# Preparation and node tables in one block, ranks inside tiles in the keys' iterations, base look-ups in the last round of node tiles

## What was changed

The two blocks become one (`prepare`), so that one barrier is gone. Loads are split and ordered anew: nodes by tiles, the q weights early, k and v later. All one-hot codes and counts are made ahead of the first tile, from destinations split once by arithmetic into a high and a low digit in bfloat16. ScalarE does all the centring, for q, k and v in turn. The transposed node rows have two buffers and the node and query transposes a PSUM bank each. The scan is in round 0. The bases are split into a high and a low bfloat16 part in rounds 1 and 2, and all ten groups of look-ups are in round 9, each as two bfloat16 matmuls, with the turned one-hots in one PSUM bank instead of two. The comparison inside tiles leaves the node stage: each supertile of the keys makes four of them on VectorE, with its own load of destination rows, and adds them to the looked-up bases there; the places of the sums are computed between keys and values. The first two loads of edge features and the clearing of their tiles are in the first block.

```diff
 class Ranks:
-    LOOKUPS = [NONE] * 6 + [((0,), (1,), ()), ((2,), (3,), (4,)), ((5,), (6,), ()), ((7,), (8,), (9,))]
-    IN_TILE = [NONE] * 6 + [((0,), (1,), ()), ((2,), (3,), (4,)), ((5,), (6,), ()), ((7,), (8,), (9,))]
+    def split_destinations(self, dve):
...
+        link(dve.tensor_scalar(high, dst, 1.0 / self.LOW, -0.5 * (self.LOW - 1) / self.LOW, ALU.mult, ALU.add))
+        link(dve.tensor_scalar(high, high, self.ROUNDING, None, ALU.add))
+        link(dve.tensor_scalar(high, high, -self.ROUNDING, None, ALU.add))
+        link(dve.tensor_copy(self.high_b[:, :], high))
+        link(dve.scalar_tensor_tensor(out=self.low_b[:, :], in0=high, scalar=-float(self.LOW), in1=dst, op0=ALU.mult, op1=ALU.add))
     def one_hots(self, dve, g):
...
+        for to, of, width in ((self.high, self.high_b, self.HIGH), (self.low, self.low_b, self.LOW)):
+            dve.tensor_tensor(to[:, tiles, :], of[:, tiles].unsqueeze(2).to_broadcast([P, self.BANK, width]),
+                              self.count[:, 0:width].unsqueeze(1).to_broadcast([P, self.BANK, width]), ALU.is_equal)\
+               .then_inc(self.one_hots_ready, 1)
+    def base_rest(self, dve):
+        dve.wait_ge(self.hi_ready, 1)
...
+        dve.scalar_tensor_tensor(out=self.base_lo[:, :, :].rearrange(flat), in0=self.base[:, 0:self.LOW * EDGE_TILES],
+                                 scalar=self.start[:, 0:1], in1=self.base_hi[:, :, :].rearrange(flat),
+                                 op0=ALU.add, op1=ALU.subtract).then_inc(self.lo_ready, 1)
     def copy_counts(self, act, g):
-        act.activation(self.counts[:, :, self.group(g)].rearrange("h l t -> h t l"),
-                       self.pB[g % 2][0:self.HIGH, :].rearrange("h (t l) -> h t l", l=self.LOW), ACT.Copy).then_inc(self.counts_ready, 1)
+        act.activation(self.counts[:, :, self.group(g)],
+                       self.pC[g % 2][0:self.HIGH, :].rearrange("h (t l) -> h l t", l=self.LOW), ACT.Copy).then_inc(self.counts_ready, 1)
     def turn(self, pe, k):
-        if k >= 2:
-            pe.wait_ge(self.turn_ready, k - 1)
+        if k:
+            pe.wait_ge(self.turn_ready, k)
         for t in range(self.TURN):
-            mm = pe.matmul(self.pB[k % 2][0:self.HIGH, t * EDGE_ROWS:(t + 1) * EDGE_ROWS],
+            mm = pe.matmul(self.pT[0:self.HIGH, t * EDGE_ROWS:(t + 1) * EDGE_ROWS],
     def look_up(self, pe, g):
         for k in range(first, first + self.TURNS):
+            pe.wait_ge(self.turn_ready, k + 1)
             if k + 1 < self.GROUPS * self.TURNS:
                 self.turn(pe, k + 1)
-            pe.wait_ge(self.turn_ready, k + 1)
             for t in range(self.TURN):
-                pe.matmul(self.pL[0:EDGE_ROWS, at * self.LOW:(at + 1) * self.LOW], self.turned[k % 2][:, t, :],
-                          base[:, :, k * self.TURN + t], start=True, stop=True).then_inc(self.looked, 1)
+                pe.matmul(to, self.turned[k % 2][:, t, :], self.base_hi[:, :, k * self.TURN + t], start=True, stop=False)
+                mm = pe.matmul(to, self.turned[k % 2][:, t, :], self.base_lo[:, :, k * self.TURN + t], start=False, stop=True)
+            mm.then_inc(self.looked, 1)
+def prepare(nc, w, keep, dram):
+        EARLY = 4
+        LOOKUPS = [()] * (T - 1) + [tuple(range(Ranks.GROUPS))]
+        ZERO_AT = (5, 7)
         def _(sp):
+            for n in range(2):
+                load_x(n)
+            load_w1("q")
+            for n in range(2, EARLY):
+                load_x(n)
+            sp.wait_ge(rows_ready, 2)
+            for half in range(2):
+                sp.dma_start(dram.dst_rows[half * HALF:(half + 1) * HALF, :], rows[:, half, 1, :]).then_inc(rows_stored, 16)
+            load_w1("k")
+            for n in range(EARLY, T):
+                load_x(n)
+            load_w1("v")
         def _(act):
+            for g in range(EARLY):
+                ranks.copy_counts(act, g)
+            act.wait_ge(small_in, 7 * 16)
+            centre("q")
+            roots(0)
+            for g in range(EARLY, Ranks.GROUPS):
+                ranks.copy_counts(act, g)
+            copy_hT(0)
+            centre("k")
+            roots(1)
+            centre("v")
+            for n in range(T):
+                squares(n)
+                for g in LOOKUPS[n]:
...
+                        ranks.copy_turned(act, k)
+                if n + 1 < T:
+                    copy_hT(n + 1)
+                copy_qT(n)
+                if n == 1:
+                    ranks.base_rounded(act)
         def _(dve):
+            take_indices()
+            ranks.split_destinations(dve)
+            for g in range(EARLY):
+                ranks.one_hots(dve, g)
+            statistics(0)
+            for g in range(EARLY, Ranks.GROUPS):
+                ranks.one_hots(dve, g)
+            scales(0)
             normalise(0)
+            split_rest("q")
+            statistics(1)
             split_h(0)
+            split_rest("k")
+            split_edge_rest("k")
+            scales(1)
...
+                if n == 0:
+                    ranks.scan(dve)
+                if n == 1:
+                    ranks.take_start(dve)
+                if n == 2:
+                    ranks.base_rest(dve)
+                for g in LOOKUPS[n]:
...
+                    ranks.pick(dve, g)
         def _(pe):
             for n in range(T):
+                first_layer(n, "k")
+                if n == 1:
                     ranks.add_totals(pe)
+                for g in LOOKUPS[n]:
                     ranks.look_up(pe, g)
                 if n + 1 < T:
                     turn_h(n + 1)
+                if n == 0:
+                    pe.wait_ge(rows_taken, 1)
+                first_layer(n, "v")
+                turn_query(n)
 def edges(nc, w, keep, late, dram):
-                    each_of("v", load_drow, at(2))
+                    each(load_drow, at(2))
-            for s in range(2):
-                load_ef(0, s, "k")
+            def rank(i, s, net, t):
...
+                dve.scalar_tensor_tensor(out=equal[s][:, t, :], in0=drow[s][:, t, :], scalar=dcol[s][:, t:t + 1], in1=earlier[:, :],
+                                         op0=ALU.is_equal, op1=ALU.mult, accum_out=rank_of[s][:, t:t + 1]).then_inc(in_ranked, 1)
+            def places(i, s, net):
...
+                dve.tensor_copy(keep.in_rank[:, tiles], rank_of[s][:, :]).then_inc(ranks_ready, 1)
+                dve.tensor_tensor(keep.place_i[0:EDGE_ROWS, tiles], keep.found[0:EDGE_ROWS, tiles], rank_of[s][0:EDGE_ROWS, :], ALU.add)\
+                   .then_inc(places_ready, SUPER)
+                if net == "k":
+                    sp.wait_ge(places_ready, SUPER * (2 * i + s + 1))
+                place_sums()
                 link(dve.memset(apart, NEG))
```

More of the change, by code:

```diff
@@ L546, in node_tables @@
[L546 to L558 removed]
+                at = ((k - first) * self.TURN + t) * self.LOW
+                to = self.pL[0:EDGE_ROWS, at:at + self.LOW]
+                pe.matmul(to, self.turned[k % 2][:, t, :], self.base_hi[:, :, k * self.TURN + t], start=True, stop=False)
+                mm = pe.matmul(to, self.turned[k % 2][:, t, :], self.base_lo[:, :, k * self.TURN + t], start=False, stop=True)
@@ L573, in node_tables @@
         q_row = [m.sb(f"q_row{b}", [R, Q_W]) for b in range(2)]
-        q_bias = m.sb("q_bias", [R, D])
-        pT = m.ps("pT")
-        pF = {net: m.ps(f"pF_{net}") for net in "kvq"}
-        pQ = m.ps("pQ")
-        ranks = Ranks(m, keep, dram)
-        zero = m.sb("zero", [P, SUM_W // 2])
-        zero_ready = m.sem("zero_ready")
-        zeroed = m.sem("zeroed")
-        w2_loaded = m.sem("w2_loaded")
-        own = m.sem("dve_own")
+        q_bias = first
+        zero = m.sb("zero", [P, SUM_W // 2])
+        pH = m.ps("pH")
+        pN = m.ps("pN")
+        pF = {n: m.ps(f"pF_{n}") for n in nets}
+        pQ = m.ps("pQ")
+        pR = m.ps("pR")
+        pL = m.ps("pL")
+        ranks = Ranks(m, keep, [pR, pQ], pL)
+        room, room_b = ranks.room[0], ranks.room[1][:, :].bitcast(F32)
+        whole = {n: of.rearrange("p (r f) -> p r f", r=KC) for n, of in
+                 (("q", room[:, 0:KC * D]), ("k", room[:, KC * D:2 * KC * D]), ("v", room_b[:, 0:KC * D]))}
+        whole_e = {"v": room[:, 2 * KC * D:2 * KC * D + D], "k": room_b[:, KC * D:KC * D + D]}
+        rows_i = q_norm[0:HALF, 0:4 * EDGE_ROWS].bitcast(I32).rearrange("t (h i p) -> t h i p", h=2, i=2)
+        rows = ranks.picked[0:HALF, :, :].rearrange("t b l -> t (b l)").rearrange("t (h i p) -> t h i p", h=2, i=2)
+        pad_i = first[0:HALF, 0:2 * P].bitcast(I32).rearrange("t (h p) -> t h p", h=2)
+        x_in = [m.sem(f"x_in{n}") for n in range(T)]
+        w1_in = {n: m.sem(f"w1_in_{n}") for n in nets}
+        w2_in = m.sem("w2_in")
+        small_in = m.sem("small_in")
+        idx_in = m.sem("idx_in")
+        consts = m.sem("consts")
+        pool_own = m.sem("pool_own")
+        own = m.sem("own")
+        rows_ready = m.sem("rows_ready")
```

(129 more changed lines are left out.)

666 lines of the change are left out of this document (282 added, 384 removed).

## The program it belongs to

```python
def _mlp(x, W1, b1, g, be, W2, b2):
    hdn = x @ W1 + b1
    hdn = _ln(hdn) * g + be
    hdn = jax.nn.relu(hdn)
    return hdn @ W2 + b2

src, dst = (edge_index[0], edge_index[1])
kv_in = jnp.concatenate([h[src], edge_feat], axis=-1)      # h = layernorm(x)
k = _mlp(kv_in, hk_W1, ...).reshape(-1, NH, HEAD)
v = _mlp(kv_in, hv_W1, ...).reshape(-1, NH, HEAD)
q = _mlp(h, hq_W1, ...).reshape(-1, NH, HEAD)
logits = jnp.sum(q[dst] * k, axis=-1) / np.float32(np.sqrt(HEAD))
mx = jax.ops.segment_max(logits, dst, num_segments=N)
ex = jnp.exp(logits - mx[dst])
den = jax.ops.segment_sum(ex, dst, num_segments=N)
alpha = ex / den[dst]
out = jax.ops.segment_sum(alpha[..., None] * v, dst, num_segments=N).reshape(N, OUT)
```

## Where the time went without the edit

| | |
|---|---|
| median of three runs | 2148.91 us (2143.18 to 2152.24) |
| the profiled execution | 2157.74 us, span 2156.0 us |
| TensorE busy in the span | 1890.1 us (88%) |
| VectorE, ScalarE, GpSimd busy | 1427.7, 1158.7, 1209.5 us |
| mean granted TensorE clock | 0.934 |
| DMA | 306.09 MB, 142 GB/s |

### Profiler output for the unedited kernel

One profiled execution on the slowest core, in us unless ns is written; L12 is line 12 of the kernel. 1 busy time (PEld: TensorE's weight loads), 2 busy tenths in 40 slices (PEclk: granted clock), 3 DMA queues, 4 the chain that ended last, 5 costly groups with the idle time before them and its releaser, 6 DMA issues. The chain is left out here.

```text
span 2156.0 us, 35503 instructions
## 1 busy us (share of the span) xinstructions
PE 1890.1 (88%) x8866; PEld 1455.7 (68%) x8866; DVE 1427.7 (66%) x3316; ACT 1158.7 (54%) x2207; POOL 1209.5 (56%) x1098
## 2 busy tenths in 40 slices
PE   0678994999999999999799999999999999478592
PEld 0456663788888888888358888788887878335361
DVE  3767554677777777777567777777777777257422
ACT  2342222666666666668246677676666666234220
POOL 0000112677777777777228788788887786433121
PEclk9987785999999999999899999999999999789697
DMA  5422333755555655655447777777777778545133
GB/s 145 152 75 84 90 102 91 227 170 153 176 172 152 173 175 152 173 176 157 152 109 133 146 150 144 131 144 146 147 146 150 140 137 200 108 139 171 49 118 120
DMA packets 207414, 306.09 MB, mean 142 GB/s; under 512 B 60207, under 2 KB 117775, under 8 KB 206963
## 3 DMA queue, kind: packets, MB, share of 16 engines
q0 software_dynamic: 77840, 194.90, 38.8%
q1 hardware_dynamic: 126003, 105.52, 17.3%
q10 hardware_dynamic: 3504, 4.88, 0.7%
HBM read 217.83 MB, written 86.89 MB: 141 GB/s over the span
## 5 line engine op out<-in xcount | busy, mean ns | idle before, releaser
L1620 PE MATMUL edges_pL<-edges_w_hi,edges_hid_hi 128*128 128x512 f32 x1280 | 529.2, 413 | 7.0 <-DVE edges_hid_lo L1410 6.9
L1622 PE MATMUL edges_pL<-edges_w_hi,edges_hid_lo 128*128 128x512 f32 x1280 | 508.2, 397 | 0.0
L1621 PE MATMUL edges_pL<-edges_w_lo,edges_hid_hi 128*128 128x512 f32 x1280 | 507.1, 396 | 0.0
L1178 POOL DMA_INDIRECT sums<-edges_wide,edges_out_at x160 | 271.6, 1697 | 78.7 <-issue 36.5
L1620 PEld LDWEIGHTS edges_pL<-edges_w_hi,edges_hid_hi 128*128 128x128 f32 x1280 | 241.6, 189 | 58.3 <-DVE edges_hid_lo L1410 9.4
L1622 PEld LDWEIGHTS edges_pL<-edges_w_hi,edges_hid_lo 128*128 128x128 f32 x1280 | 241.8, 189 | 58.1
L1621 PEld LDWEIGHTS edges_pL<-edges_w_lo,edges_hid_hi 128*128 128x128 f32 x1280 | 243.0, 190 | 47.9
L1410 DVE TENSOR_TENSOR edges_hid_lo<-edges_hid,edges_hid_hi 128x1024 fp32r<-128x1024 f32 x160 | 196.0, 1225 | 102.8 <-ACT edges_hid_hi L1263 102.1
L1381 DVE TENSOR_TENSOR edges_first<-edges_pF,edges_table 128x512 f32<-128x512 f32 x320 | 218.5, 683 | 30.8 <-PE edges_pF L1592 12.3
L1233 ACT ACTIVATE edges_square<-edges_first 128x512 bf16<-128x512 f32 x320 | 199.3, 623 | 52.1 <-DVE edges_first L1381 51.0
L1144 POOL DMA_INDIRECT edges_table<-first_layer_k,edges_src_at x160 | 187.4, 1171 | 69.6 <-issue 54.2
(11 more groups left out here) (393 smaller groups left out, 3603.6 us busy)
## 6 DMA issues: line engine op xcount, KB each, us to landing
edges_ef<-in_edge_attr SPq DMA_DIRECT2D x80, 250.0 KB
tokens<-edges_weighted SPq DMA_DIRECT2D x40, 260.0 KB
node_drow<-dst_rows POOLq DMA_DIRECT2D x40, 256.0 KB, 3.6
edges_drow<-dst_rows SPq DMA_DIRECT2D x40, 256.0 KB, 6.8
sums<-node_zero SPq DMA_DIRECT2D x2, 2992.0 KB
outp_sums<-sums SPq DMA_DIRECT2D x20, 265.6 KB
expert_out<-ffn_y SPq DMA_DIRECT2D x17, 256.0 KB
late_room<-in_L_ffn_W SPq DMA_DIRECT2D x8, 512.0 KB, 12.0
```

The lines of the kernel that those rows point to most:

```text
L1178: pool.indirect_dma_start(out=dram.sums[t % SUM_TABLES], out_offset=where, in_=sum_out[:, t, :], in_offset=None, compute_op=ALU.add).then_ ...
L1620: pe.matmul(pL[t % 2][:, :], hi, w2_hi[:, c, :], start=(c == 0), stop=False)
L1621: pe.matmul(pL[t % 2][:, :], hi, w2_lo[:, c, :], start=False, stop=False)
L1622: mm = pe.matmul(pL[t % 2][:, :], lo, w2_hi[:, c, :], start=False, stop=(c == KC - 1))
```

## On the chip

Change in run time: -3.3%.

The changed kernel takes 2078.6 us (median of four runs, 2078.01 to 2080.95) against 2150.57 us for the kernel before in the same comparison; the ratio is 0.9672, 95% interval 0.9645 to 0.9699. That is 3.3%, or about 70 us, faster. The profiled span fell from 2156.0 to 2076.4 us. Those 79.6 us are a few more than the timed runs give, because the profiled execution of the kernel before (2157.74 us) lies above all its timed runs. The kernel before scatters more than the others: its executions in all comparisons lie between 2138.35 and 2158.1 us, those of the changed kernel within 3 us. So a difference between its one trace and another trace can be off by several us.

What follows compares the result with a forecast made beforehand. The prediction took the kernel, where the change acts, to be a chain on TensorE that begins late; its terms -10 - 15 - 7 - 8 + 4 = -36 us gave 2113 us, range 2085 to 2143.

Steps and rivals of the forecast that it cites:

- earlier start: Before the first tile: first weights ready near 45 us, not 62, with round 0 held up; net 7 us saved.
- TensorE's time on look-ups and turns: Base look-ups in the node stage: 74 us become 64 with bfloat16 passes and turns sharing one PSUM bank; 10 us saved.
- the ten tiles, all the rest from the first query row to the last query product: Node tiles: 21 us each become 19.5 us with two buffers and no one-hots between them; 15 us saved.
- hand-over to the edges: Between node tiles and edges: final arithmetic gone and first edge features in place, 8 of 15 idle us saved.
- keys and all behind them: Keys' 40 steps: comparisons moved there add 1.5 to 2 us of VectorE each; 4 us charged, with later sum places.
- The forecast for a slower kernel: Keys and look-ups: TensorE delayed over 1 us in each of 40 steps, 2 us a turn; about 2160 us, chance 0.05.

## Afterwards

### Why the direction was right and the size was half

The prediction said 36 us faster with a range that ended at 64 us faster; the kernel got 70 us faster (ratio 0.9672, 0.9645 to 0.9699). The cause is the stage before the edges, which got 76 us shorter in the traces (first edge product at 287.5 us instead of 363.2 us): about 20 us by an earlier start, 23 us in rounds 0 to 5, and 33 us in rounds 6 to 9 with the look-ups. A round is one of ten node tiles, from its query row to the next tile's. In rounds 1 to 5 TensorE stood idle for 23.1 of 96.2 us before and for 2.8 of 69.2 us after; in rounds 6 to 9 it worked 32.0 us less (143.9 us before, 111.9 us after).

Term by term, what was forecast for the traces' 79.6 us, and what the traces have:

| term | forecast | measured |
|---|---|---|
| TensorE's time on look-ups and turns | -10 us | -10.2 us |
| the ten tiles, all the rest from the first query row to the last query product | -15 | -45.5 |
| earlier start | -7 net | -20.2 |
| hand-over to the edges | -8 | +0.2 |
| keys and all behind them | +4 | -3.9 |

The term that failed is the tiles'. The first one came out by luck, as is told below.

**The length of a tile's round was mis-sized.** The step said: 283 us less 74 us of look-ups are 209 us for ten tiles, 21 each, and the change makes them 19.5 us. From the first query row to the last query product, less TensorE's time on look-ups and turns, the ten tiles took 197.6 us before and 152.1 us after. A round after takes 12.65 us when nothing else is in it (TensorE busy throughout from 118.5 to 181.7 us at a granted clock of 1.00). The 19.5 us came from no row. What should have been read is the wait list of rounds 0 to 5 before:

```profile
ACT node_square L740 <- DVE node_first L654: 49.0, 6, 10.6
PEld node_pT L767 <- ACT node_hT L732: 18.3, 6, 4.4
PE node_pT L767 <- ACT node_hT L732: 16.6, 6, 4.1
DVE node_hT_lo L647 <- ACT node_hT L732: 15.9, 5, 4.9
```

TensorE waited 16.6 us for ScalarE's copies of the transposed tile. ScalarE was late for two reasons: it waited 49.0 us for VectorE, which in most of these rounds took the tile's query row only behind three groups of one-hots, and it then had up to three copies of counts to make first. Here are these copies before (23.0 us busy, 2589 ns for one):

```profile
L491 ACT ACTIVATE node_counts<-node_bank 40x512 bf16<-40x512 f32 x10 | 23.0, 2589 | 10.9 <-PE node_bank L509 10.9
```

and in the kernel after, by its two banks (least, median and greatest duration in ns, then first and last start):

```profile
L251 ACT ACTIVATE prep_counts<-prep_pR x5: 573/590/591, 16.9 to 34.5; 40x512 bf16<-40x512 f32 x5
L251 ACT ACTIVATE prep_counts<-prep_pQ x5: 577/590/590, 18.2 to 35.0; 40x512 bf16<-40x512 f32 x5
```

The copy moves the same 40x512 elements. Writing neighbouring elements and reading PSUM with a step takes 0.59 us; reading in order and writing bfloat16 elements 320 bytes apart took 2.6 us. The Trainium skill, "SBUF — State Buffer", section "Door 1: The DMA port swizzle", says that SBUF has 16-byte lines and that each access that crosses to a new line pays. The two kernels agree in direction; that the line is the cause is not isolated here. The prediction left these copies out altogether. It named the one-hots but gave them no price: three groups in a round were some 10 us (3.3 us each); the new form needs 1.34 us for a group and stands ahead of the tiles, while the first loads are still under way.

What each piece is worth was tried on the changed kernel. With single buffers and one bank for both transposes it took 2087.01 us (ratio to the kernel before 0.9705, interval 0.9674 to 0.9736) and a round 14.14 us. With the one-hots and counts back in the rounds, in their new forms, it took 2085.81 us (0.9721, 0.9697 to 0.9745). With both, and the old forms of one-hots and copies, it took 2122.89 us (0.9885, 0.9862 to 0.9908). So the work between tiles, by its size, is the largest part of what lengthens the rounds of the changed kernel. One-hots and copies were not tried apart. The last run overshoots: its rounds 1 to 5 take 106.3 us, the kernel before's 96.2 and the changed kernel's 69.2. Why is not shown, and so these runs can't be read as exact shares of the 22.7 us.

**The look-ups' 10 us were right by luck.** The step said: 55.5 us of float32 matmuls and 18.3 us of turns are 74 us; with turn and copy alternating through one bank they become 64 us. In TensorE's time that is what the traces have, 73.8 and 63.6 us, and the stretch of the look-ups took 68.7 us. But the bank was not what set it. At the low clock (0.50 granted, 1.2 GHz) turns follow each other every 1.51 us, and TensorE has no gap in this time: the turn takes 0.54 us and the eight bfloat16 matmuls 0.97 us, while ScalarE's copy is done 0.29 us ahead of the next turn. The two bfloat16 passes were estimated at a third of the float32 ones, with no row behind it; a look-up took 0.21 us against 0.46 us, so nearly a half. The forecast for a slower kernel, about 2160 us, wanted 2 us a turn and over 1 us in each of the keys' steps; neither came, and its own terms add up to 2171 us (2113, 36 more in the keys, 22 more for forty turns).

And the same look-ups cost more or less with the clock that they are given. The timeline of the kernel before shows one turn and its look-ups starting 2.35 us after the last one at the low clock:

```profile
327.67 0.61 PE L523 MATMUL node_bank<-node_ident_b,node_high 125*40 125x125 bf16 x4
...
328.21 1.88 PE L542 MATMUL node_looked<-node_base,node_turned 40*125 40x32 f32 x8
...
330.02 0.61 PE L523 MATMUL node_bank<-node_ident_b,node_high 125*40 125x125 bf16 x4
```

Others ran at the upper level, 1.31 us apart. Rounds 6 to 9 up to the last query product, in five kernels (us):

| kernel | length | TensorE on look-ups and turns | TensorE on all else | TensorE idle | granted clock |
|---|---|---|---|---|---|
| before | 156.4 | 73.8 | 70.1 | 12.5 | 0.72 |
| before, without the comparisons | 142.2 | 69.5 | 66.3 | 6.3 | 0.75 |
| after, with float32 look-ups | 156.4 | 97.5 | 47.9 | 11.0 | 0.67 |
| after | 123.4 | 63.6 | 48.3 | 11.5 | 0.72 |
| after, look-ups spread over the rounds | 123.5 | 57.7 | 55.7 | 10.1 | 0.74 |

In the kernel before some of the look-ups ran at the upper level, and some of the tiles' wide matmuls at the lower one: nearly the same work (191 and 200 matmuls) took 70.1 us instead of 48.3. The prediction counted this loss as the tiles' own length. Going back to float32 look-ups alone made the changed kernel take 2106.2 us (0.9788, 0.9751 to 0.9824), that is 25 us longer by the ratios, 28 us by the medians and 29.4 us in the trace: 33.0 us more in rounds 6 to 9, and 3.6 us less in front of them, where the base is no longer split. That is the largest step shown for one edit. So the format is worth far more in the new order, where all look-ups stand together at the low clock, than the 10 us that TensorE's time on them fell by.

**All look-ups in the last round: worth nothing by itself.** Spread over rounds 6 to 9 again they gave 2076.7 us (0.9651, 0.9622 to 0.9681), with the last query product at 266.76 us instead of 267.21 us. TensorE does them one after the other in either place, and the low clock comes with them: 0.50 granted from 192.2 to 256.5 us in the changed kernel, after the tiles at 1.00. What the look-ups gain by spreading (5.9 us), the tiles lose (7.4 us).

**The comparisons inside tiles were held to cost nothing where they stood.** The prediction charged their new place and gave no credit for the old one. Without them, the kernel before took 2136.61 us (0.9956, 0.9937 to 0.9975), so leaving out all of them is worth some 10 us, 14.2 us in rounds 6 to 9 of the trace. In their new place they cost nothing that shows, against the 4 us charged: TensorE is busy for 400 of 400 us in the keys with VectorE at 82%. This and the look-ups' format don't add up to more than the 33.0 us of rounds 6 to 9: the changed kernel with float32 look-ups needs 156.4 us for them, just what the kernel before needed with the comparisons. By the table it gives the 14.2 us back in two parts: TensorE works 9.5 us more than in the kernel before without the comparisons (145.4 against 135.9 us, at a clock of 0.67 instead of 0.75), and it is idle for 4.7 us more.

**The earlier start was larger than said.** 7 us net were forecast, 20.2 us are there up to the first query row, of which round 0 returns 4.4 us (23.1 us instead of 18.7), as it holds the centring of v and the scan (10.82 us of VectorE). The traces show why. Before, VectorE waited 24.7 us for the whole of the nodes, and the rest of the block and a barrier had to end before the first tile:

```profile
DVE prep_stats L260 <- DMA early_x<-in_x: 24.7, 1, 24.7
```

After, it starts on single tiles, at 20.0 us instead of 36.1:

```profile
L588 DVE BATCH_NORM_STATS2 prep_stats<-prep_x 125x6 f32<-125x512 f32 x10 | 6.2, 682 | 1.5 <-DMA prep_x<-in_x 1.5
```

No run isolates this part.

**The hand-over saved nothing, where 8 us were forecast.** The edge features are in place and TensorE turns them at 276.41 us, at once. But the first product then waits until 287.47 us:

```profile
276.41 1.09 PE L1649 MATMUL edges_pF<-keep_ident,keep_ef 128*128 128x128 f32 x4 [9.23 <-PEq L100]
...
282.50 1.91 ACT L1364 ACTIVATE edges_w_hi<-edges_hid 128x2048 fp32r<-128x2048 f32 x1 [19.07 <-DMA edges_hid<-in_L_gnn_hk_W]
284.52 2.29 DVE L1622 TENSOR_TENSOR edges_w_lo<-edges_hid,edges_w_hi 128x2048 fp32r<-128x2048 f32 x1 [7.82 <-ACT edges_w_hi L1364]
...
287.47 0.80 PE L1640 MATMUL edges_pF<-keep_w1e_hi_k,edges_efT_hi 128*128 128x512 f32 x1 [9.97 <-DVE edges_efT_lo L1374]
```

In program order, the low part of the edge features stands on VectorE behind the split of the second layer's weights. Their load starts only after the barrier and lands near 282.5 us, and nothing of that was changed. In the kernel before this split and the load of the edge features had ended together:

```profile
358.56 2.29 DVE L1572 TENSOR_TENSOR edges_w_lo<-edges_hid,edges_w_hi 128x2048 fp32r<-128x2048 f32 x1 [7.15 <-ACT edges_w_hi L1363]
...
360.65 1.12 PE L1599 MATMUL edges_pF<-keep_ident,edges_ef 128*128 128x128 f32 x4 [17.64 <-DMA edges_ef<-in_edge_attr]
```

So with one of the two waits taken away, the other still ended as late. Nor did it help that the final arithmetic was gone: from the last query product to the first work behind the barrier it was 8.0 us before and 9.2 us after.

### What to carry to other kernels

Take a stage's floor from what its busiest engine needs when nothing stands between; here 19.5 us were allowed for a round that takes 12.65 us. Look at the granted clock before a busy time is carried over to another place: the same float32 look-ups and turns took 73.8 us of TensorE spread over four rounds, and 97.5 us together at the low clock. Look in each engine's program at what stands ahead of the copy that the next tile waits for: a cheap-looking copy with scattered writes there costs its full length in every round. Before a prefetch is credited, find the wait behind the one that it removes.

### What the runs showed of the hardware

- A ScalarE copy of 40x512 float32 elements from PSUM to bfloat16 took 0.59 us with neighbouring writes and a stepped PSUM read, and 2.4 to 2.7 us with writes 320 bytes apart. Back to back the slow ones overlap a little: three took 6.86 us.
- Two bfloat16 matmuls (40x125 weights, 32 columns each) start some 0.21 us after the last pair at the low clock and 0.12 us at the high one; the float32 look-up, recorded as two instructions, took 0.46 and 0.25 us. Splitting a value into two bfloat16 parts halved TensorE's time on it.
- TensorE at 55.52 us busy of 64.30 us in look-ups was granted 0.50 throughout, where the tiles ahead of them, busy all the time with wide matmuls, had 1.00.
